# Handing turned one-hots over in two parts, and comparing from PSUM, in a four-layer graph network kernel

## The chip, the cores and the metric

One core of one Trainium2 chip runs the kernel in one launch. The metric is the device time of that launch in microseconds. TensorE (PE), its weight loads (PEld), VectorE (DVE), ScalarE (ACT), GpSimd (POOL) and the DMA queue engine (SP) each work through their own instruction list and meet only at semaphores.

## What is computed

Four graph layers run one after the other over 6,250 nodes of 128 features and 100,000 edges, sorted by their target node. Each layer takes `h = relu(layernorm(x))` and adds its result to `x`.

```python
# layer 1: messages over edges, summed at the source row
messages = softplus([h[row], h[col], edge_attr] @ W1 + b1) @ W2 + b2
aggregated = segment_sum(messages, row)
# layer 3: attention over the edges that enter a node, four heads
alpha = leaky(a_i[row] + a_j[col])
alpha = softmax of alpha over the edges of one col
out = segment_sum(h[col] * alpha, col)
```

Layer 0 is a mean over neighbours with a small network, layer 2 an attention with one head. Neither is touched by the change.

## The kernel before

**Pairs and units.** Edges are cut into tiles of 128 and nodes into blocks of 128. A *pair* is a tile and a block that it touches; there are 830 pairs (840 when filled up). For every pair a 128x128 *one-hot* matrix says which edge belongs to which node of the block. A matmul with a one-hot gathers or sums rows; since a one-hot is needed in both directions, PE also turns it (a transpose with an identity), and ACT copies the turned one-hots from PSUM to SBUF. Five pairs (`H = 5`) make a *unit*.

**Layer 1, second pass.** It has 168 units: `ITERS1 = 28` rounds of a loop with `V = 6` units, and `ring1` has six places for the units' rows. The order on each engine is written out by hand, with a lag for each step. For unit n:

- SP (`message_rows`, L424 to L431) loads five positions from the table `regs` into registers, waits until unit n-6 has been summed (`s_seg1`) and read, and issues five DMAs of message rows.
- DVE (`take_payload`, L1668 and L1669) reads the keys from the landed rows. In the same slot of its list follow `add_pre` of unit n-2 (L1675, L1677), `soft` of unit n-3 (L1682) and `add_up1` of unit n-4 (L1656, five additions into the accumulators).
- POOL (`one_hots1`, L591) makes five one-hots from the keys.
- PE's slot is `turn_hot` of unit n-1 (L882, five transposes), `add_own` of unit n-1 (L895: the turned one-hots times a block of projected nodes, ten instructions), and `sum_up1` of unit n-3 (L907, ten instructions).
- ACT's slot is `turned_hot` of unit n-1 (L1183, 512 columns from one PSUM bank, then L1184, 128 columns from the next) and `soft_tail` of unit n-2 (three passes of 640 columns, L1160 to L1162).

`add_own` waits once, for all five turned one-hots; `s_hot_turned` is raised by the second of the two ACT copies.

**Layer 3's scores.** It has `ITERS3 = 17` rounds. POOL gathers 18 batches of rows in each (L644), in three groups of six; ahead of each group's last gather it copies the next six indices (L625), and it may not run further ahead than `s_got3` says. DVE makes one-hots of five or four tiles (`one_hots3`, L1981, bf16), picks values by a second, narrow one-hot (`select3`: L1990, L1995, L2000) and takes the gathered rows (`take3`, L2005). PE turns the one-hots (L1005) and picks rows with them (L1017); ACT copies the turned one-hots (L1295, L1297). Both comparisons read the row of counts 0, 1, 2, ... from `iota` in SBUF. Layers 0 and 2 have such a row in PSUM for their own one-hots (`counts0`, `counts2`, used at L1479), though layer 0's first rounds still read `iota`.

Of the kernel before, what the change touches and what calls it, by code (L numbers as in the profile page):

```python
# [15 lines left out]
BF16 = mybir.dt.bfloat16  # L16
I32 = mybir.dt.int32
ALU = mybir.AluOpType
ACT = mybir.ActivationFunctionType
AX = mybir.AxisListType.X  # L20

P = 128
# [3 lines left out]
NB = 52  # L26
# [9 lines left out]
H = 5  # L36
# [21 lines left out]
MINE3 = (5, 5, 5, 4, 5, 4)  # L58
# [39 lines left out]
def first(i):  # L98
    return isinstance(i, int) and i == 0
# [25 lines left out]
def gnn_kernel(nc, x, src, dst, edge_attr_128, L0_gnn_W1, L0_gnn_b1, L0_gnn_W2, L0_gnn_b2, L0_gnn_gamma,  # L125
               L0_gnn_beta, L1_gnn_W1, L1_gnn_b1, L1_gnn_W2, L1_gnn_b2, L1_gnn_U1, L1_gnn_ub1, L1_gnn_U2,
               L1_gnn_ub2, L1_gnn_gamma, L1_gnn_beta, L2_gnn_W, L2_gnn_attn, L3_gnn_weight, L3_gnn_att, out):
    with ExitStack() as ctx:
        def sb(name, shape, dt=F32):
            return ctx.enter_context(nc.sbuf_tensor(name, shape, dt))  # L130

        def sem(name):
            return ctx.enter_context(nc.semaphore(name))
# [27 lines left out]
        iota = sb("iota", [P, PAIRS])  # L161
        lane = sb("lane", [P, 1])
        lanes = sb("lanes", [P, CH])
        ident = sb("ident", [P, P])
        ones = sb("ones", [P, P])
        identb = sb("identb", [P, P], BF16)
# [37 lines left out]
        PS = [ctx.enter_context(nc.psum_tensor(f"PS{k}", [P, 512], F32)) for k in range(8)]  # L204


        counts0, counts2 = PS[7][:, 0:P], PS[4][:, 0:P]
        tpos_late = PS[6][:, 0:R * BLOCKS].rearrange("p (t h) -> p t h", h=BLOCKS)


# [6 lines left out]
        def spread_ps(h, q, n=1):  # L217

            at = NB * 4 * (q % 2)
            return PS[3 * h + q // 2][:, at:at + n * NB * 4]  # L220

        def turn_ps(q):
# [7 lines left out]
        hot1 = [a[:, h * H:h * H + H, :] for a in (onehot, edge) for h in range(2)] + [  # L230
            a.rearrange("p (q e) -> p q e", e=P) for a in (dst_rel[:, 0:H * P], src_idx[:, 0:H * P].bitcast(F32))]
        soft1 = (lnp[:, :, :], lnq[:, :, :])

        def hot_turn_ps(q):
            return PS[4 + q // 4][:, P * (q % 4):P * (q % 4) + P]

        def own_ps(q):
            return PS[6 + q // 4][:, D * (q % 4):D * (q % 4) + D]

        def pre_ps(h, q):  # L240
# [64 lines left out]
        hi_oh = ctw[:, 4704:4704 + H * NB].rearrange("p (r b) -> p r b", b=NB)  # L305
# [6 lines left out]
        onehotb = onehot[:, 0:H, :].rearrange("p a f -> p (a f)").bitcast(BF16).rearrange("p (r f) -> p r f", f=P)  # L312
# [58 lines left out]
        s_hot_turn, s_hot_turned, s_own, s_soft = (sem(n) for n in ("s_hot_turn", "s_hot_turned", "s_own", "s_soft"))  # L371
# [22 lines left out]
        s_oh3, s_turn3, s_turned3, s_sel3, s_took3 = (  # L394
            sem(n) for n in ("s_oh3", "s_turn3", "s_turned3", "s_sel3", "s_took3"))
# [14 lines left out]
        def blocks_of(row, parity, k):  # L410

            row += 32 * parity
            return regs[row:row + 1, bass.ds(STRIDE * k, H)]
# [244 lines left out]
        def _(pe):  # L658
# [216 lines left out]
            def turn_hot(i, u):  # L875

                n = V * i + u
                pe.wait_ge(s_oh1s, n + 1)
                if not (first(i) and u == 0):
                    pe.wait_ge(s_hot_turned, n)  # L880
                for q in range(H):
                    last = nc.tensor.transpose(hot_turn_ps(q), hot1[u][:, q, :], ident[:, :])  # L882
                last.then_inc(s_hot_turn, 1)

            def add_own(i, u):

                n, h = V * i + u, u % 2
                _, blocks = nc.values_load_multi_w_load_instructions(
                    blocks_of(64, u % 2, V // 2 * i + u // 2), engines=[mybir.EngineType.PE], min_val=0,
                    max_val=BLOCKS - 1, skip_runtime_bounds_check_because=IN_RANGE)  # L890
                pe.wait_ge(s_hot_turned, n + 1)
                if not (first(i) and u == 0):
                    pe.wait_ge(s_sum1, n)
                for q in range(H):
                    last = nc.tensor.matmul(own_ps(q), tw[:, (h * H + q) * P:(h * H + q + 1) * P],  # L895
                                            Hn[:, bass.ds(blocks[q], 1), :].rearrange("p a f -> p (a f)"),
                                            start=True, stop=True)
                last.then_inc(s_own, 1)
# [12 lines left out]
            def messages1(i):  # L911
                for u in range(V):
                    for of, lag in ((turn_hot, 1), (add_own, 1), (sum_up1, 3)):
                        at = earlier(i, u, lag)
                        if at:
                            of(*at)
# [81 lines left out]
            def turn3(i, u):  # L998

                n = V * i + u  # L1000
                pe.wait_ge(s_oh3, n + 1)
                if not (first(i) and u == 0):
                    pe.wait_ge(s_turned3, n)
                for q in range(MINE3[u]):
                    last = nc.tensor.matmul(PS[6 + q // 4][:, q % 4 * P:q % 4 * P + P], onehotb[:, u % 2 * H + q, :],  # L1005
                                            identb[:, :], start=True, stop=True)
                last.then_inc(s_turn3, 1)

            def pick3(i, u):
# [34 lines left out]
        def _(act):  # L1044
# [132 lines left out]
            def turned_hot(i, u):  # L1177

                n, to = V * i + u, tw[:, u % 2 * H * P:(u % 2 + 1) * H * P]
                act.wait_ge(s_hot_turn, n + 1)  # L1180
                if not (first(i) and u < 2):
                    act.wait_ge(s_own, n - 1)
                nc.scalar.activation(to[:, 0:512], PS[4][:, :], ACT.Copy)  # L1183
                nc.scalar.activation(to[:, 512:640], PS[5][:, 0:P], ACT.Copy).then_inc(s_hot_turned, 1)  # L1184

            def soft_tail(i, u):

# [100 lines left out]
            def turned3(i, u):  # L1288

                n, h = V * i + u, u % 2  # L1290
                act.wait_ge(s_turn3, n + 1)
                if not (first(i) and u < 2):
                    act.wait_ge(s_sel3, n - 1)
                to = twb[:, h * H:h * H + H, :].rearrange("p r f -> p (r f)")
                last = nc.scalar.activation(to[:, 0:512], PS[6][:, :], ACT.Copy)  # L1295
                if MINE3[u] > 4:
                    last = nc.scalar.activation(to[:, 512:640], PS[7][:, 0:P], ACT.Copy)  # L1297
                last.then_inc(s_turned3, 1)

            def scores(i):  # L1300
                for u in range(V):
# [7 lines left out]
        def _(dve):  # L1309
            done = Tally(dve, s_dve)  # L1310

            def step(ins):

                done(ins)
                done.wait()

            v = nc.vector
# [65 lines left out]
            for c in range(CH):  # L1383
                last = v.tensor_scalar(sel[:, c, :], kpair, lanes[:, c:c + 1], None, ALU.is_equal)
# [154 lines left out]
            for c in range(CH):  # L1539
                last = v.tensor_scalar(sel[:, c, :], kpair, lanes[:, c:c + 1], None, ALU.is_equal)  # L1540
# [10 lines left out]
            for half in range(2):  # L1551
                part = slice(half * HP, half * HP + HP)
# [412 lines left out]
            step(v.tensor_scalar(join4, join01, -1.0, 1e38, ALU.add, ALU.mult))  # L1965
            v.tensor_scalar(whole4, whole01, -1.0, 1e38, ALU.add, ALU.mult).then_inc(s_carry, 1)
            dve.wait_ge(s_carryp, 1)
            v.memset(whole_row[:, P:P + 1], -1e38)
            for k, to in enumerate((whole_row[:, 0:P], join_row, ends_row)):
                step(v.tensor_copy(to, PS[5][0:4, P * k:P * k + P]))  # L1970
# [4 lines left out]
            def one_hots3(i, u):  # L1975

                n, w = V * i + u, MINE3[u]
                if not (first(i) and u < 2):
                    dve.wait_ge(s_turn3, n - 1)
                to = onehotb[:, u % 2 * H:u % 2 * H + w, :]  # L1980
                v.tensor_tensor(to, iota[:, 0:P].unsqueeze(1).to_broadcast([P, w, P]),  # L1981
                                lo3[:, bass.ds(FETCHED + PICK3 * i + sum(MINE3[:u]), w)].unsqueeze(2)
                                .to_broadcast([P, w, P]), ALU.is_equal).then_inc(s_oh3, 1)

            def select3(i, u):

                n, w = V * i + u, MINE3[u]
                at = FETCHED + PICK3 * i + sum(MINE3[:u])
                done.wait()
                step(v.tensor_tensor(hi_oh[:, 0:w, :], iota[:, 0:NB].unsqueeze(1).to_broadcast([P, w, NB]),  # L1990
                                     hi3[:, bass.ds(at, w)].unsqueeze(2).to_broadcast([P, w, NB]), ALU.is_equal))
                dve.wait_ge(s_sel3, n + 1)
                for q in range(0, w, 2):
                    m = min(2, w - q)
                    last = v.tensor_tensor(picked[:, q:q + m], spread_ps(u % 2, q, m).rearrange(  # L1995
                        "p (q f b) -> p q f b", q=m, f=4), hi_oh[:, q:q + m, :].unsqueeze(2).to_broadcast([P, m, 4, NB]),
                        ALU.mult)
                last.then_inc(s_took3, 1)
                dve.wait_ge(s_took3, n + 1)
                done(v.tensor_reduce(SI[:, bass.ds(at, w), :], picked[:, 0:w], AX, ALU.add))  # L2000
# [63 lines left out]
            for c in range(4):  # L2064
                last = v.scalar_tensor_tensor(UP[:, :, c], pref01, got4[:, c:c + 1], UP[:, :, c], ALU.mult, ALU.add)
# [5 lines left out]
            for g in range(LAST):  # L2071
                part = slice(LAST * g, LAST * g + LAST)
# [34 lines left out]
```

## Time and profile before

| | us |
|---|---|
| median of 3 runs | 5229.5 (5221.4 to 5231.23) |
| the profiled execution | 5222.65 |
| its span, first to last instruction | 5220.8 |
| layer 1, first pass (1423 to 2523) | 1100 |
| layer 1, second pass (2523 to 3213) | 690 |
| layer 2, edges (3441 to 4525) | 1084 |
| layer 3, scores (4667 to 5069) | 402 |

PE is busy for 55% of the span, DVE for 58%, ACT for 27%, POOL for 67%; the mean granted clock of PE is 0.726 of full speed. A busy share over the whole span mixes stages that are held up by different engines, so the stages are read one by one: which wait comes last in each, and how long each engine's own work is without its waits. Times in the trace are from the span's start.

### The profile page before, as it was taken

Reading aid. Unit: us, or ns where it says so; the run is one execution under the profiler, and the core shown is the slowest. Engines: PE = TensorE matmul, PEld = TensorE weight load, DVE = VectorE, ACT = ScalarE, POOL = GpSimd, SP = SyncE. Lnnn points to the kernel's source line nnn. Section 1 sums busy time; section 2 is a strip of 40 time slices with the busy share of each in tenths; the row PEclk is TensorE's granted clock in tenths of the full one; section 3 lists DMA queues with packets and bytes.
Section 4 is the critical chain, followed back from the end, with each engine's and each line's share of the span. In section 5 each row is a group of like instructions: output and inputs, shape, how many; then the busy total and the mean of one; then the engine's idle time right before and its main releaser. Section 6 shows DMA issues by size and latency. Waiting matters only on the chain.

```text
span 5220.8 us, 89010 instructions
## 1 busy us (share of the span) xinstructions
PE 2872.9 (55%) x17829; PEld 2415.3 (46%) x17830; DVE 3040.1 (58%) x8966; ACT 1402.0 (27%) x3758; POOL 3511.0 (67%) x4307
## 2 busy tenths in 40 slices
PE   5655545541566666666677776255555555345540
PEld 1444444430366666666567676234444444334430
DVE  6755555558522222222577776756666666648995
ACT  1000000000322222222477775143333333331110
POOL 1677777771077777777788884047777777457763
PEclk6766666665798888888899998665555555568785
DMA  2111111110033333333333331022222222210001
GB/s 66 40 51 52 52 52 52 52 52 14 6 100 99 100 99 100 99 100 99 81 84 85 84 85 39 4 64 52 52 52 52 52 53 52 32 30 3 3 3 38
DMA packets 361935, 298.03 MB, mean 57 GB/s; under 512 B 82916, under 2 KB 320180, under 8 KB 361510
## 3 DMA queue, kind: packets, MB, share of 16 engines
q0 software_dynamic: 92960, 164.77, 12.3%
q1 hardware_dynamic: 264836, 131.56, 9.9%
q10 hardware_dynamic: 4098, 1.25, 0.1%
q8 instruction: 13, 0.21, 0.0%
q14 instruction: 28, 0.23, 0.0%
HBM read 230.88 MB, written 69.68 MB: 58 GB/s over the span
## 4 chain that ended last, share of the span: by engine, by line
POOL 36%; issue 26%; PE 16%; DVE 9%; DMA 6%; ACT 3%; POOLq 2%; DVEq 1%; SPq 1%; ACTq 0%
POOL mrow L541 11%; POOL rows L541 11%; DMA messages<-mrow,pidx 6%; POOL messages L577 5%; POOL edge L644 5%; PE PS L895 4%; PE PS L907 4%; PE PS L882 2%; POOL idxs L517 1%; PE PS L805 1%; POOL mrow L652 1%; ACT turned L1184 1%; PE PS L681 1%; DVE mrow L1404 1%; POOL pidx L517 1%
## 5 line engine op out<-in xcount | busy, mean ns | idle before, releaser
L577 POOL DMA_INDIRECT messages<-mrow,pidx x830 | 816.0, 983 | 331.6 <-issue 249.5
L541 POOL DMA_INDIRECT rows<-table,idxs x840 | 805.8, 959 | 257.7 <-issue 203.5
L541 POOL DMA_INDIRECT mrow<-table,idxs x830 | 794.9, 958 | 229.3 <-issue 202.4
L828 PE MATMUL PS<-ident,onehot 128*128 128x128 f32 x830 | 234.0, 315 | 380.1 <-DVE onehot L1479 370.3
L1612 DVE TENSOR_SCALAR mrow<-pay 128x10 f32 (+1 forms) x166 | 27.3, 164 | 710.0 <-DMA messages<-mrow,pidx 710.0
L1471 DVE TENSOR_TENSOR ACC<-ACC,PS 128x129 f32 x830 | 240.2, 289 | 334.2 <-PE PS L731 232.0
L1479 DVE TENSOR_TENSOR onehot<-PS,dst_rel 128x640 f32<-128x640 f32 x474 | 387.4, 817 | 11.5
L644 POOL DMA_INDIRECT edge<-table,idxs x306 | 294.2, 961 | 86.6 <-issue 77.6
L895 PE MATMUL PS<-Hn,turned 128*128 x1680 | 233.5, 287 | 163.6 <-ACT turned L1184 163.6
L828 PEld LDWEIGHTS PS<-ident,onehot 128*128 128x128 f32 x830 | 130.7, 157 | 409.9 <-DVE onehot L1479 201.0
L731 PE MATMUL PS<-rows,onehot 128*128 128x129 f32 x840 | 171.5, 375 | 232.4 <-DMA rows<-table,idxs 163.1
L1857 DVE SCALAR_TENSOR_TENSOR lnp<-iota,dst_rel,BT 128x128 f32<-128x128 f32 x845 | 295.9, 351 | 2.1 <-issue 1.2
L895 PEld LDWEIGHTS PS<-Hn,turned 128*128 128x128 f32 x1680 | 202.2, 193 | 203.1 <-issue 203.1
L731 PE MATMUL PS<-mrow,onehot 128*128 128x129 f32 x820 | 165.0, 371 | 226.2 <-DMA mrow<-table,idxs 169.6
L731 PEld LDWEIGHTS PS<-rows,onehot 128*128 128x128 f32 x840 | 151.4, 274 | 245.4 <-issue 231.2
L731 PEld LDWEIGHTS PS<-mrow,onehot 128*128 128x128 f32 x820 | 145.5, 270 | 238.5 <-issue 230.4
L1118 ACT ACTIVATE ACC<-ACC 128x6656 f32<-128x6656 f32 x1 | 5.8, 5762 | 908.2 <-DVE ACC L1519 908.2
L871 PE MATMUL PS<-rows,onehot 128*128 128x130 f32 x840 | 211.5, 438 | 61.3 <-ACT rows L1258 36.5
L871 PE MATMUL PS<-mrow,onehot 128*128 128x130 f32 x840 | 211.4, 438 | 40.3 <-ACT mrow L1258 24.0
L829 PE MATMUL PS<-ident,edge 128*128 128x128 f32 x830 | 230.7, 310 | 0.0
L1173 ACT ACTIVATE turned<-PS 128x512 f32<-128x512 f32 (+1 forms) x249 | 113.1, 527 | 435.1 <-PE PS L829 429.1
L871 PEld LDWEIGHTS PS<-rows,onehot 128*128 128x128 f32 x840 | 187.8, 332 | 84.2 <-issue 84.2
(464 smaller groups left out, 8561.1 us busy)
## 6 DMA issues: line engine op xcount, KB each, us to landing
edge<-in_edge_attr_dram SPq DMA_DIRECT2D x830, 64.0 KB
rows<-messages SPq DMA_DIRECT2D x280, 66.0 KB
mrow<-messages SPq DMA_DIRECT2D x280, 66.0 KB, 1.9
pay<-messages SPq DMA_DIRECT2D x280, 66.0 KB, 1.9
rows<-table,idxs POOLq DMA_INDIRECT x840
mrow<-table,idxs POOLq DMA_INDIRECT x830
messages<-mrow,pidx POOLq DMA_INDIRECT x830
edge<-table,idxs POOLq DMA_INDIRECT x306, 2.3
```

The costliest lines, as they stand in the source:

```text
L541: nc.gpsimd.indirect_dma_start(rings[h // 2][:, j % R, 0:width], None, table[:, :], bass.IndirectOffsetOnAxis(idxs[:, j:j + 1], 0)).then_i ...
L577: nc.gpsimd.indirect_dma_start(messages[:, :], bass.IndirectOffsetOnAxis(pidx[:, j:j + 1], 0), mrow[:, j, :], None, bounds_check=E - 1, oo ...
L644: nc.gpsimd.indirect_dma_start(g8[:, j, :], None, table3[:, :], bass.IndirectOffsetOnAxis(idxs[:, j:j + 1], 0)).then_inc(s_row3[k], 16)
L731: last = nc.tensor.matmul(seg_ps(h, q), onehot[:, h * H + q, :], (rows, mrow)[r][:, h * H + q, 0:129], start=True, stop=True)
L828: nc.tensor.transpose(turn_ps(q)[:, 0:P], onehot[:, h * H + q, :], ident[:, :])
L829: last = nc.tensor.transpose(turn_ps(q)[:, P:2 * P], edge[:, h * H + q, :], ident[:, :])
L871: last = nc.tensor.matmul(seg_ps(h, q, 130), onehot[:, h * H + q, :], (rows, mrow)[u // 2][:, h * H + q, 0:130], start=True, stop=True)
L895: last = nc.tensor.matmul(own_ps(q), tw[:, (h * H + q) * P:(h * H + q + 1) * P], Hn[:, bass.ds(blocks[q], 1), :].rearrange("p a f -> p (a ...
L907: last = nc.tensor.matmul(seg_ps(h, q), hot1[u][:, q, :], ring1[u][:, q, 0:129], start=True, stop=True)
L1471: last = v.tensor_tensor(to, to, seg_ps(h, q), ALU.add)
L1479: v.tensor_tensor(onehot[:, h * H:h * H + H, :], counts[:, 0:P].unsqueeze(1).to_broadcast([P, H, P]), keys.unsqueeze(2).to_broadcast([P, H ...
L1857: done(v.scalar_tensor_tensor(lnp[:, q, :], iota[:, 0:P], src_relS[:, bass.ds(H * n + q, 1)], BT[:, bass.ds(blocks[q], 1), :].rearrange("p ...
```

## The change

In layer 1's second pass the five turned one-hots lie three in one PSUM bank and two in the next, where they lay four and one. PE raises `s_hot_turn` after the third transpose and after the fifth, ACT copies 384 and then 256 columns and raises `s_hot_turned` after each, and `add_own` waits for the first part ahead of its first matmul and for the second part ahead of its fourth.

In layer 3 the row of counts is copied once into PSUM (`counts3`), and both comparisons, `one_hots3` and `select3`, read it there. Its place was used by the fifth turned one-hot; so the turned one-hots become bf16 in PSUM, all in one bank, by a transpose in place of a matmul with the identity, and one ACT copy takes all of them.

```diff
@@ -204,7 +204,8 @@
         PS = [ctx.enter_context(nc.psum_tensor(f"PS{k}", [P, 512], F32)) for k in range(8)]
 
 
-        counts0, counts2 = PS[7][:, 0:P], PS[4][:, 0:P]
+        counts0, counts2, counts3 = PS[7][:, 0:P], PS[4][:, 0:P], PS[7][:, 0:P]
+        turned3_ps = PS[6][:, 0:H * P // 2].bitcast(BF16)
         tpos_late = PS[6][:, 0:R * BLOCKS].rearrange("p (t h) -> p t h", h=BLOCKS)
 
 
@@ -232,7 +233,7 @@
         soft1 = (lnp[:, :, :], lnq[:, :, :])
 
         def hot_turn_ps(q):
-            return PS[4 + q // 4][:, P * (q % 4):P * (q % 4) + P]
+            return PS[4 + q // 3][:, P * (q % 3):P * (q % 3) + P]
 
         def own_ps(q):
             return PS[6 + q // 4][:, D * (q % 4):D * (q % 4) + D]
@@ -877,10 +878,11 @@
                 n = V * i + u
                 pe.wait_ge(s_oh1s, n + 1)
                 if not (first(i) and u == 0):
-                    pe.wait_ge(s_hot_turned, n)
-                for q in range(H):
-                    last = nc.tensor.transpose(hot_turn_ps(q), hot1[u][:, q, :], ident[:, :])
-                last.then_inc(s_hot_turn, 1)
+                    pe.wait_ge(s_hot_turned, 2 * n)
+                for part in ((0, 1, 2), (3, 4)):
+                    for q in part:
+                        last = nc.tensor.transpose(hot_turn_ps(q), hot1[u][:, q, :], ident[:, :])
+                    last.then_inc(s_hot_turn, 1)
 
             def add_own(i, u):
 
@@ -888,10 +890,11 @@
                 _, blocks = nc.values_load_multi_w_load_instructions(
                     blocks_of(64, u % 2, V // 2 * i + u // 2), engines=[mybir.EngineType.PE], min_val=0,
                     max_val=BLOCKS - 1, skip_runtime_bounds_check_because=IN_RANGE)
-                pe.wait_ge(s_hot_turned, n + 1)
                 if not (first(i) and u == 0):
                     pe.wait_ge(s_sum1, n)
                 for q in range(H):
+                    if q in (0, 3):
+                        pe.wait_ge(s_hot_turned, 2 * n + 1 + q // 3)
                     last = nc.tensor.matmul(own_ps(q), tw[:, (h * H + q) * P:(h * H + q + 1) * P],
                                             Hn[:, bass.ds(blocks[q], 1), :].rearrange("p a f -> p (a f)"),
                                             start=True, stop=True)
@@ -1002,8 +1005,7 @@
                 if not (first(i) and u == 0):
                     pe.wait_ge(s_turned3, n)
                 for q in range(MINE3[u]):
-                    last = nc.tensor.matmul(PS[6 + q // 4][:, q % 4 * P:q % 4 * P + P], onehotb[:, u % 2 * H + q, :],
-                                            identb[:, :], start=True, stop=True)
+                    last = nc.tensor.transpose(turned3_ps[:, q * P:q * P + P], onehotb[:, u % 2 * H + q, :], identb[:, :])
                 last.then_inc(s_turn3, 1)
 
             def pick3(i, u):
@@ -1177,11 +1179,12 @@
             def turned_hot(i, u):
 
                 n, to = V * i + u, tw[:, u % 2 * H * P:(u % 2 + 1) * H * P]
-                act.wait_ge(s_hot_turn, n + 1)
                 if not (first(i) and u < 2):
                     act.wait_ge(s_own, n - 1)
-                nc.scalar.activation(to[:, 0:512], PS[4][:, :], ACT.Copy)
-                nc.scalar.activation(to[:, 512:640], PS[5][:, 0:P], ACT.Copy).then_inc(s_hot_turned, 1)
+                act.wait_ge(s_hot_turn, 2 * n + 1)
+                nc.scalar.activation(to[:, 0:3 * P], PS[4][:, 0:3 * P], ACT.Copy).then_inc(s_hot_turned, 1)
+                act.wait_ge(s_hot_turn, 2 * n + 2)
+                nc.scalar.activation(to[:, 3 * P:5 * P], PS[5][:, 0:2 * P], ACT.Copy).then_inc(s_hot_turned, 1)
 
             def soft_tail(i, u):
 
@@ -1292,10 +1295,8 @@
                 if not (first(i) and u < 2):
                     act.wait_ge(s_sel3, n - 1)
                 to = twb[:, h * H:h * H + H, :].rearrange("p r f -> p (r f)")
-                last = nc.scalar.activation(to[:, 0:512], PS[6][:, :], ACT.Copy)
-                if MINE3[u] > 4:
-                    last = nc.scalar.activation(to[:, 512:640], PS[7][:, 0:P], ACT.Copy)
-                last.then_inc(s_turned3, 1)
+                n_turned = MINE3[u] * P
+                nc.scalar.activation(to[:, 0:n_turned], turned3_ps[:, 0:n_turned], ACT.Copy).then_inc(s_turned3, 1)
 
             def scores(i):
                 for u in range(V):
@@ -1965,6 +1966,7 @@
             step(v.tensor_scalar(join4, join01, -1.0, 1e38, ALU.add, ALU.mult))
             v.tensor_scalar(whole4, whole01, -1.0, 1e38, ALU.add, ALU.mult).then_inc(s_carry, 1)
             dve.wait_ge(s_carryp, 1)
+            v.tensor_copy(counts3, iota[:, 0:P])
             v.memset(whole_row[:, P:P + 1], -1e38)
             for k, to in enumerate((whole_row[:, 0:P], join_row, ends_row)):
                 step(v.tensor_copy(to, PS[5][0:4, P * k:P * k + P]))
@@ -1978,7 +1980,7 @@
                 if not (first(i) and u < 2):
                     dve.wait_ge(s_turn3, n - 1)
                 to = onehotb[:, u % 2 * H:u % 2 * H + w, :]
-                v.tensor_tensor(to, iota[:, 0:P].unsqueeze(1).to_broadcast([P, w, P]),
+                v.tensor_tensor(to, counts3.unsqueeze(1).to_broadcast([P, w, P]),
                                 lo3[:, bass.ds(FETCHED + PICK3 * i + sum(MINE3[:u]), w)].unsqueeze(2)
                                 .to_broadcast([P, w, P]), ALU.is_equal).then_inc(s_oh3, 1)
 
@@ -1987,7 +1989,7 @@
                 n, w = V * i + u, MINE3[u]
                 at = FETCHED + PICK3 * i + sum(MINE3[:u])
                 done.wait()
-                step(v.tensor_tensor(hi_oh[:, 0:w, :], iota[:, 0:NB].unsqueeze(1).to_broadcast([P, w, NB]),
+                step(v.tensor_tensor(hi_oh[:, 0:w, :], counts3[:, 0:NB].unsqueeze(1).to_broadcast([P, w, NB]),
                                      hi3[:, bass.ds(at, w)].unsqueeze(2).to_broadcast([P, w, NB]), ALU.is_equal))
                 dve.wait_ge(s_sel3, n + 1)
                 for q in range(0, w, 2):
```

## Rows read from the trace of the kernel before

**Rows 1.** Stages: us; PE, PEld, DVE, ACT, POOL busy; clock; DMA share; GB/s

```profile
2523.00:3213.00 690.00, 516.34 (x4200) 476.11 (x4200) 504.12 (x1681) 481.02 (x840) 568.63 (x840) 0.98 0.35 82
...
4667.00:5069.00 402.00, 212.58 (x1867) 174.80 (x1868) 357.78 (x619) 72.10 (x167) 313.68 (x357) 0.81 0.08 7
```

**Rows 2.** Waits in layer 1's second pass: total us, times, longest

```profile
PE PS L895 <- ACT turned L1184: 163.6, 168, 2.4
...
DVE key L1668 <- DMA rows<-messages: 9.1, 3, 5.6
```

**Rows 3.** Timeline of one unit of that pass: start us, us, engine, line

```profile
2903.94 0.71 PE L882 MATMUL PS<-ident,edge 128*128 128x128 f32 x5
...
2904.68 0.60 ACT L1183 ACTIVATE turned<-PS 128x512 f32<-128x512 f32 x1 [1.06 <-PE PS L882]
...
2905.18 0.27 ACT L1184 ACTIVATE turned<-PS 128x128 f32<-128x128 f32 x1
...
2905.59 1.38 PE L895 MATMUL PS<-Hn,turned 128*128 x10 [0.94 <-ACT turned L1184]
...
2906.80 1.28 PE L907 MATMUL PS<-rows,onehot 128*128 128x129 f32 x10
...
2907.92 0.71 PE L882 MATMUL PS<-ident,dst_rel 128*128 128x128 f32 x5
```

**Rows 4.** SP in that pass: its waits, its DMA issues, its register loads

```profile
SPq L431 <- PE PS L907: 23.8, 58, 0.7
...
2908.25 2.40 SPq L431 DMA_DIRECT2D rows<-messages  x5
...
2912.23 2.40 SPq L431 DMA_DIRECT2D mrow<-messages  x5
...
L424 SPq TENSOR_LOAD <-regs x1: 1080/1080/1080, 2910.8 to 2910.8; - x1
...
L424 SPq TENSOR_LOAD <-regs x1: 517/517/517, 2774.7 to 2774.7; - x1
...
L431 SPq DMA_DIRECT2D pay<-messages x280: 332/333/667, 2536.8 to 3190.9; - x140
...
DMA to landing us min/median/max: 1.7/1.9/3.3
```

**Rows 5.** POOL in that pass: two units, one round apart

```profile
2886.70 3.48 POOL L591 TENSOR_SCALAR onehot<-iota,key 128x128 f32<-128x128 f32 x5 [1.08 <-DVE payS L1669]
2890.34 3.32 POOL L591 TENSOR_SCALAR onehot<-iota,key 128x128 f32<-128x128 f32 x5 [0.16 <-issue]
...
2910.74 3.48 POOL L591 TENSOR_SCALAR onehot<-iota,key 128x128 f32<-128x128 f32 x5 [1.08 <-DVE payS L1669]
```

**Rows 6.** Timeline of the pass's last unit

```profile
3203.47 1.38 PE L895 MATMUL PS<-Hn,turned 128*128 x10 [2.36 <-ACT turned L1184]
```

**Rows 7.** Layer 3's scores, by group: count, busy us, mean ns, idle before

```profile
L625 POOL COPY idxs<-payS 128x6 int32 x48 | 18.9, 395 | 0.2
```

**Rows 8.** POOL's index copies in layer 0, first and later rounds

```profile
L517 POOL COPY idxs<-src_idx 128x5 int32 x21 | 5.3, 252 | 0.1
...
L517 POOL COPY idxs<-src_idx 128x5 int32 x136 | 26.8, 197 | 0.6
```

**Rows 9.** DVE's waits in layer 3, whole and after its first two rounds

```profile
DVE CT L2005 <- DMA edge<-table,idxs: 21.6, 11, 15.8
...
DVE CT L2005 <- DMA edge<-table,idxs: 2.1, 6, 0.4
```

**Rows 10.** DVE one-hots: layer 3 from SBUF, layer 0 from PSUM

```profile
L1981 DVE TENSOR_TENSOR onehot<-iota,CT 128x640 bf16<-128x640 f32 x68 | 56.0, 824 | 7.3 <-issue 6.6
...
L1479 DVE TENSOR_TENSOR onehot<-PS,dst_rel 128x640 f32<-128x640 f32 x136 | 111.5, 820 | 9.7
```

**Rows 11.** PE in the pass's first units: its matmuls, its clock

```profile
2536.62 2.50 PE L895 MATMUL PS<-Hn,turned 128*128 x10 [0.94 <-ACT turned L1184]
...
2529.80:2538.50 8.70, 6.78 (x29) 5.99 (x30) 1.36 (x6) 3.49 (x7) 6.82 (x12) 0.50 0.40 90
```

## The prediction, made before the changed kernel was run

> **What bounds the kernel now.** I read the stages first, then in the two that the change touches the waits, then a timeline of one repeat, then each engine's own list without its waits. The two stages are layer 1's second pass (690 us) and layer 3's scores (402 us) [rows 1].
>
> In the second pass the waits show a ring of two: PE waits 163.6 us for ACT's second copy, in each of 168 units [rows 2], and ACT waits 1.06 us of a unit for PE's transposes [rows 3]. One unit [rows 3]: the five transposes start at 2903.94, ACT's copy at 2904.68 (0.29 us after the fifth transpose, which starts at +0.45), the 128-column copy runs 2905.18 to 2905.45, PE's next matmul starts at 2905.59, 0.14 later. Ten own matmuls take 1.21 us to issue (2905.59 to 2906.80), ten sums 1.12 (to 2907.92), five transposes 0.56. So a unit is 3.98 us, of which 1.09 is PE with nothing to do while it waits for ACT. A whole round of six units is 24.04 us (2886.70 to 2910.74 [rows 5]), since two of its six take 0.08 more; 4.007 us per unit.
>
> What would be next? POOL's six units take 20.37 us of a round, and between two units with nothing to wait for lie 0.16 us (3.48 from 2886.70, then 2890.34 [rows 5]). With five such gaps and a round's end of 0.16 to 1.08 it needs 21.3 to 22.3 us a round. And SP, which no busy share shows: five DMAs take 2.40 us, and one unit's issue started at 2908.25, the next at 2912.23, though the register load between them (1.08) began 0.15 after the last DMA [rows 4]. From the load's end to the first DMA are 0.34 us, register work and two semaphores. That unit is 3.98 us long, as long as PE's, with almost no waiting in it. SP waited for PE in 58 of 168 units, 23.8 us in all [rows 4]. So SP's own list is 24.04 - 23.8/28 = 23.19 us a round, 3.87 a unit. It runs only 3.5% faster than the pass does now.
>
> In layer 3 POOL's gathers follow each other without a wait, and DVE waits only 2.1 us for them after its first two rounds, 21.6 in all, of which 15.8 before the first rows land [rows 9]. Both are the bound.
>
> **The change part by part, second pass.** Transposes: same five. The third starts at +0.22, so ACT starts at +0.51 rather than +0.74. Copies: 512 columns take 0.597 and 128 take 0.272 (0.60 and 0.27 in [rows 3]), 0.85 ns a column; 384 columns take 0.49, 256 take 0.38. Own matmuls: start 0.14 after the first copy, at 0.51 + 0.49 + 0.14 = +1.14 instead of +1.65. Second copy: starts after the first has issued, about +0.90, and ends by +1.30; its matmuls are due at 1.14 + 6 x 0.12 = +1.87, so it is hidden by 0.4 us, and would cost only what exceeds that. The added waits: two semaphores more per unit on ACT and PE. Behind ACT's second wait is the soft tail, which starts 0.2 earlier than now; behind PE's are four matmuls. PE's unit becomes 3.98 - 0.51 = 3.47, a round 21.0 us.
>
> That is less than POOL's 21.3 to 22.3 and well below SP's 23.19. So the round falls to SP's 23.19, and 23.8 us of the pass are what SP can give. Two corrections at the ends. At the end SP is now ahead: its last issue begins at 3190.9 and lands 1.9 later [rows 4], and the last unit's own matmuls start at 3203.47 [rows 6]. Without PE's queue: landed at 3192.8 - 23.8 = 3169.0; keys 0.3, signal 0.3, one-hots 3.4 give 3173.0. The unit ahead is 3.9 earlier (3169.1); own matmuls done +2.5, DVE's addition 0.9, ACT's soft tail, which comes ahead of the last copy, 2.2: 3174.7; copy and signal 0.6: 3175.3. That is 28.1 before 3203.47, so 4.3 more. At the start about 1 us of SP's waits stays, since PE starts slowly there. Sum: -23.8 - 4.3 + 1.1 = **-27 us**.
>
> Is SP's own time fixed? Its register load takes 1.07 us in six of eight successive units and 0.52 in two: in the eight from 2774.7 it is 517 and 518 ns, then six times 1063 to 1075, then 527 again ([rows 4] show one short and one long), and this pattern holds for the pass whether SP waits afterwards or not. The five words lie 20 bytes further every second unit, which would give such a period; I take the duration as belonging to the place read, not to traffic.
>
> The Trainium skill, "DMA: Bandwidth & Descriptors", section "Latency and other measured facts", gives a register load from a tensor a floor of about 600 ns. The short loads of the trace lie at it, six in eight do not; by the page's figure for all of them SP would drop out as the bound and POOL's list would set the round, which is the first rival. I go by the rows.
>
> **Layer 3.** Removed: matmuls with the identity, and one of two ACT copies. PE and ACT wait for DVE's one-hots there, ACT is busy 72 of 402 us [rows 1], so both edits cost and give nothing; if that cover were gone they would be worth the 0.27 us of a copy. Added: one copy into PSUM, under 0.3 us. Changed: 204 comparisons of DVE read PSUM. For 128x640 the row from SBUF is 824 ns, the row from PSUM (fp32 out, layer 0) 820 [rows 10]; no row has bf16 out with counts in PSUM. Bounds: 0 to -0.01 us each by these, +0.06 each by a general start cost, that is -2 to +12 us. I take 0. What moves is POOL: its index copies take 395 ns here [rows 7], 252 in layer 0 while that layer compares from SBUF and 197 once it compares from PSUM [rows 8]. 48 copies x 0.2 = 9.5 us come off POOL's list. DVE can use of it only its waits for rows: 21.6 - 15.8 = 5.8 us at most, 2.1 at least. **-4 us**.
>
> **Sum.** -27 - 4 = -31. The profiled execution took 5222.65 (span 5220.8, 1.85 around it) and would take 5191.7; it lies 6.8 below the median of 5229.5, from which the prediction is 5198.5. The runs before spread over 10 us, so a change of 0.2% (10 us) is about what a measurement can tell.
>
> **The rivals.**
>
> 1. *POOL sets the pass* (the loads become short or SP overlaps them). For it: two loads in eight are short. Against: the fixed pattern. A round of 21.3 to 22.3: 24.04 - 21.8 = 2.2 x 28 = -62, with layer 3 -66: 5164. Chance 0.10.
> 2. *Half the gain.* DVE reads keys of unit n ahead of its addition for unit n-2; today it waits for rows there 3 times in `rows` [rows 2], and with SP as bound it waits in every unit. I find 3.0 us of DVE work in 3.87, so slack, but if a late key also delays PE's sums, SP's places come free later. -8 to -20: about 5215. Chance 0.10.
> 3. *No change*: a second hidden chain as long as SP's. Against it: SP's 23.8 us of waits are real and for PE. Within 10 us of 5229.5. Chance 0.05.
> 4. *Slower, by PE's clock.* The pass has a granted clock of 0.98 (2.4 GHz). At its start, after a long idle, it was 0.50 (1.2 GHz), and ten own matmuls took 2.50 us, not 1.38 [rows 11]. A unit at that level would be about 2.89 + 0.6 longer in all, 2.5 us over SP's. It outweighs the gain from 12 of 168 units on. Against it: PE's idle per unit falls from 1.09 to 0.98. If a quarter of the units ran so: +105 - 31, 5300. Chance 0.03.
>
> My own case, SP sets the pass: 0.72, with 5189 to 5208 (layer 3 from -12 to +4, SP's waits used up by 20 to 28 us, and the spread of runs).
>
> Faster by over 0.2%: 0.72 + 0.10 + two thirds of rival 2 + half of the small rest = 0.89. Within: 0.07. Slower: 0.04, rival 4 and DVE's comparisons costing 0.15 us more each. The range for 8 in 10 takes the first case and most of rival 2, and the upper end of DVE's cost: 5184 to 5216.
>
> **What would show it.** PE's matmul starts 1.14 after the first transpose where its one-hots are there in time; ACT's two copies 0.49 and 0.38; SP no longer waits for PE's sums (below 3 us), its loads stay 1.07 and 0.52; PE and POOL instead wait for one-hots and keys, DVE for rows in most units; the pass is 663 us. In layer 3 the index copies fall to 0.20 and POOL begins to wait for DVE. Wrong would be: SP's loads at 0.52 throughout, a pass below 645, or DVE's comparisons above 0.85 us.

## The result and the profile after

The changed kernel takes 5181.37 us (median of 4 runs, 5176.34 to 5183.61), against 5226.16 (4 runs) for the kernel before on the same chip: ratio 0.9913, 95% interval 0.9896 to 0.993. The forecast was 5198 with a range of 5184 to 5216. It had the sign and the bound of the pass right and the gain too small, so that the median lies 2.6 us below its range: 31 us forecast, 45 by the medians, 39.0 between the two profiled executions (5222.65 and 5183.61).

The start times of the same instructions in both traces show where the 39.0 us lie (us):

| stretch | before | after | difference | forecast |
|---|---|---|---|---|
| start to the pass's first DMA issue | 2522.22 | 2520.55 | -1.67 | 0 |
| first to last DMA issue of the pass | 668.64 | 644.90 | -23.74 | -23.8 + 1.1 |
| last DMA issue to the last addition | 21.53 | 17.27 | -4.26 | -4.3 |
| last addition to layer 3's first gather | 1455.21 | 1459.27 | +4.06 | 0 |
| layer 3, first to last gather | 398.63 | 385.17 | -13.46 | -4 |
| from there to the end | 154.59 | 154.63 | +0.04 | 0 |

The second pass first. Its waits in the kernel after, as those of [rows 2] and [rows 4] (engine, line, what for: us, times, longest):

```profile
ACT turned L1185 <- PE PS L884: 182.5, 167, 30.6
...
PE PS L898 <- ACT turned L1185: 69.8, 150, 2.0
DVE key L1669 <- DMA rows<-messages: 59.0, 50, 5.4
...
DVE key L1669 <- DMA mrow<-messages: 42.6, 46, 4.0
DVE key L1669 <- DMA pay<-messages: 37.5, 46, 2.0
POOL onehot L592 <- DVE payS L1670: 31.6, 42, 6.7
PE PS L884 <- POOL onehot L592: 22.9, 38, 12.1
```

PE waits 69.8 us for ACT where it waited 163.6 [rows 2]. SP has no row left (23.8 us before [rows 4]); instead DVE waits for landed rows in 142 units (50 + 46 + 46), where it did so in 5 (3 for `rows` [rows 2], 2 for `mrow`). So the pass goes at SP's pace. The chain of work that ended last in 2900 to 2925, by line, says it outright, with SP's two kinds of load there (start, us, what; SP issues the DMAs in L432 and loads its registers in L425):

```profile
by line: SPq L432 51.2%; SPq L425 26.8%; issue 20.6%; SPq L429 0.8%; SPq L90 0.6%; SPq L430 0.5%
...
2915.95 1.07 SPq L425
2919.87 0.52 SPq L425
2923.22 0.52 SPq L425
```

The chain runs through SP alone, and the loads keep the pattern of [rows 4]. One unit's ring, as in [rows 3]:

```profile
2902.09 0.76 PE L884 MATMUL PS<-ident,onehot 128*128 128x128 f32 x5
2902.12 3.45 POOL L592 TENSOR_SCALAR edge<-iota,key 128x128 f32<-128x128 f32 x5 [0.17 <-PE PS L910]
2902.67 0.49 ACT L1185 ACTIVATE turned<-PS 128x384 f32<-128x384 f32 x1 [0.76 <-PE PS L884]
2903.05 0.38 ACT L1187 ACTIVATE turned<-PS 128x256 f32<-128x256 f32 x1
2903.30 1.38 PE L898 MATMUL PS<-Hn,turned 128*128 x10 [0.45 <-ACT turned L1185]
...
2905.71 0.76 PE L884 MATMUL PS<-ident,edge 128*128 128x128 f32 x5
```

PE's own matmuls start 1.21 us after the first transpose, where 1.65 stood before.

Layer 3, by group, as in [rows 7] and [rows 10], and POOL's and DVE's waits of [rows 9]:

```profile
L645 POOL DMA_INDIRECT edge<-table,idxs x306 | 290.2, 948 | 86.5 <-issue 74.5 <-POOL idxs L626 9.0 <-DVE CT L2007 3.0
L1983 DVE TENSOR_TENSOR onehot<-PS,CT 128x640 bf16<-128x640 f32 x66 | 54.0, 818 | 4.1 <-issue 4.0
...
L1299 ACT ACTIVATE turned<-PS 128x640 bf16<-128x640 bf16 x66 | 46.4, 703 | 221.2 <-PE PS L1008 221.2
...
L626 POOL COPY idxs<-payS 128x6 int32 x48 | 9.4, 197 | 0.2
```

```profile
DVE CT L2007 <- DMA edge<-table,idxs: 15.5, 4, 13.9
...
POOL edge L645 <- DVE CT L2007: 3.0, 10, 0.3
```

DVE's one-hot of 640 columns takes 818 ns (824 before), POOL's index copy 197 (395 before [rows 7]), and POOL's 306 gathers sum to 290.2 us (294.2 before). POOL begins to wait for DVE a little. A round, from its first gather to the next one's, was 23.50 us on the mean of rounds 4 to 16 and is 22.72 to 22.77 in every round; DVE falls in step with that.

Of the +4.06 us, 2.5 lie in layer 1's update, right behind the pass, in code that the change does not touch; the other 1.5 are spread over what follows, up to the first gather. The windows from the pass's last addition to the `node_mean` result, in the kernel before, the changed kernel, and two experiments below that run the same code there (us; PE, PEld, DVE, ACT, POOL busy; granted clock):

```profile
3212.69:3307.70 95.01, 58.23 (x312) 52.08 (x312) 52.17 (x108) 40.02 (x66) 0.00 (x0) 0.73 0.00 0
```

```profile
3183.02:3280.56 97.54, 59.30 (x312) 53.03 (x312) 52.30 (x108) 40.02 (x66) 0.00 (x0) 0.73 0.00 0
```

```profile
3185.05:3277.37 92.32, 55.06 (x312) 49.27 (x312) 51.97 (x108) 40.03 (x66) 0.00 (x0) 0.76 0.00 0
```

```profile
3114.87:3204.62 89.75, 52.14 (x312) 46.23 (x312) 51.79 (x108) 40.02 (x66) 0.00 (x0) 0.79 0.00 0
```

DVE and ACT do the same work in nearly the same time everywhere; PE's busy time falls where the granted clock is higher, 58.2 us at 0.73 and 52.1 at 0.79. Between the first two windows the clock is the same to two digits, and PE's busy time differs by 1.1 of the 2.5 us. Over all traces the stretch takes 92.7 to 95.0 us in the three with the pass as before and 89.8 to 100.4 in the eight with the changed pass (five of them 99.7 to 100.4, clock 0.71 to 0.72). So this stretch alone moves a single trace by up to 10 us, with the same code in it and the clock as the one thing seen to differ; whether the changed pass makes the lower clock likelier is not settled (the three have a mean of 94.0 us, the eight of 97.5).

### The profile page after: what moved, and what is told of

It reads as the page before. It is cut to its first block, busy times and chain, and to the rows that moved or that the text cites. A ratio compares the mean times of both kernels' runs of the same rounds, so it can differ in the third digit from the quotient of the medians.

```text
span 5181.8 us, 89157 instructions
## 1 busy us (share of the span) xinstructions
PE 2899.7 (56%) x17829; PEld 2421.5 (47%) x17830; DVE 3017.5 (58%) x8967; ACT 1400.6 (27%) x3690; POOL 3503.0 (68%) x4307
## 4 chain that ended last, share of the span: by engine, by line
POOL 34%; issue 27%; DVE 11%; SPq 10%; PE 7%; DMA 6%; POOLq 2%; ACT 2%; DVEq 1%; ACTq 0%
POOL mrow L542 12%; POOL rows L542 11%; SPq L432 6%; DMA messages<-mrow,pidx 5%; POOL messages L578 5%; SPq L425 3%; POOL edge L645 3%; POOL idxs L518 1%; PE PS L806 1%; POOL mrow L653 1%; PE PS L842 1%; PE PS L844 1%; DVE CT L1997 1%; PE PS L682 1%; DVE mrow L1405 1%
## 5 line engine op out<-in xcount | busy, mean ns | idle before, releaser
L645 POOL DMA_INDIRECT edge<-table,idxs x306 | 290.2, 948 | 86.5 <-issue 74.5
L898 PE MATMUL PS<-Hn,turned 128*128 x1680 | 232.4, 286 | 84.6 <-ACT turned L1185 69.8
L732 PEld LDWEIGHTS PS<-rows,onehot 128*128 128x128 f32 x840 | 154.8, 279 | 243.1 <-issue 230.0
L1175 ACT ACTIVATE rows<-PS 128x512 f32<-128x512 f32 (+1 forms) x249 | 113.1, 527 | 429.9 <-PE PS L830 414.0
```

The costliest lines, as they stand in the source:

```text
L645: nc.gpsimd.indirect_dma_start(g8[:, j, :], None, table3[:, :], bass.IndirectOffsetOnAxis(idxs[:, j:j + 1], 0)).then_inc(s_row3[k], 16)
L732: last = nc.tensor.matmul(seg_ps(h, q), onehot[:, h * H + q, :], (rows, mrow)[r][:, h * H + q, 0:129], start=True, stop=True)
```

## The experiments

**Each half of the change alone.** The pass alone is the kernel before with:

```diff
-            return PS[4 + q // 4][:, P * (q % 4):P * (q % 4) + P]
+            return PS[4 + q // 3][:, P * (q % 3):P * (q % 3) + P]
...
-                nc.scalar.activation(to[:, 0:512], PS[4][:, :], ACT.Copy)
+                nc.scalar.activation(to[:, 0:3 * P], PS[4][:, 0:3 * P], ACT.Copy).then_inc(s_hot_turned, 1)
```

and the waits that belong to it; layer 3 alone is the kernel before with `counts3`, the bf16 transposes and the one ACT copy.

> The kernel before with the second pass's part alone: the turned one-hots handed over three and two; layer 3 as before. My theory, SP's own list sets the pass: from SP's first issue to its last 645 us (before 668.6, changed kernel 644.9), from there to the last addition 17.3 (before 21.5), no wait of SP for PE's sums, and layer 3's gathers over 398.6 us as before. Ratio to the kernel before 0.9946 (28 us less). Rival, the two parts share something (layer 3 gains from where the pass ends, or the pass from layer 3's edit): a ratio below 0.993 or above 0.996.

> The kernel before with layer 3's part alone: counts in PSUM for both comparisons, turned one-hots as bf16 in one bank. Theory: POOL paces layer 3, so that all of its list's shortening counts: first to last gather 385.2 us instead of 398.6, rounds of 22.72 us instead of 23.5, index copies 197 ns instead of 395, ratio 0.9974 (13.4 us less). The prediction's step, DVE can use only its visible waits: 2 to 6 us less, ratio about 0.999.

The pass alone: 5196.57 us, ratio 0.9953 (0.9939 to 0.9966), first to last issue 644.6, layer 3 at 399.8. Layer 3 alone: 5205.48, ratio 0.9968 (0.9956 to 0.998), the pass at 667.5, layer 3 at 385.6 with rounds of 22.75. Their product is 0.9921, against 0.9913 for the whole: within the noise the two add up, and each is where the table has it. Layer 3's interval, 10 to 23 us, excludes the 4 of the forecast.

**Is it the place that a register load reads?** The five words of a unit lie 20 bytes behind those of the one before. This copies the table once, into one with a step of eight words, in the changed kernel and in the kernel before. (Laid out so from the start it would need more SBUF than is left: 3,328 bytes of a partition for a later tensor, where 2,496 would be free.)

```diff
+            for row in (64, 96):
+                v.tensor_copy(places8[row:row + 1, :].rearrange("p (k q) -> p k q", q=STRIDE)[:, :, 0:H],
+                              regs[row:row + 1, PLACES_AT:PLACES_AT + H * (UNITS // 2)].rearrange("p (k q) -> p k q", q=H))
...
-                    places_of(64, u % 2, V // 2 * i + u // 2), engines=[mybir.EngineType.SP], min_val=0, max_val=LASTBASE,
+                    places8[64 + 32 * (u % 2):65 + 32 * (u % 2), bass.ds(STRIDE * (V // 2 * i + u // 2), H)],
+                    engines=[mybir.EngineType.SP], min_val=0, max_val=LASTBASE,
```

> The changed kernel, with the positions of the second pass copied once, ahead of the pass, into a table in which each unit's five words begin at a multiple of 32 bytes (one DVE copy for each of two rows, under 2 us in all); nothing else differs. Theory: the length of SP's register load belongs to the place that it reads, so all 168 take 0.52 us (now six of eight 1.07, two 0.52: mean 0.93). SP's list falls by 6 x 0.41 = 2.5 us a round, from 23.0 to 20.6, and SP stops being the pass's bound; POOL's list (20.4 us of one-hots and gaps of 0.16 and more, 21.3 to 22.3 a round) takes over. The time from the first to the last DMA issue of the pass falls from 645 to between 595 and 625 us, SP waits again for PE or for places, and the whole is 20 to 48 us below the changed kernel: ratio to the kernel before 0.982 to 0.988. Rival A: the duration belongs to traffic or to the load's order, not to the place: loads stay 1.07 and 0.52, the pass 645, ratio 0.991 to 0.992. Rival B: the loads become short, but another chain is nearly as long as SP's (PE or DVE): less than 10 us, ratio 0.9895 to 0.991.

> The same aligned table of positions in the kernel before, whose one-hots are handed over in one part. Theory: the ring of PE and ACT (3.98 us a unit) is the bound there and SP's list of 3.87 us is only the next one, so shorter loads give nothing: loads 0.52 us throughout, SP's waits grow from 24 us to 24 + 168 x 0.41 = about 93 us, the pass from first to last issue 660 to 669 us, ratio 0.998 to 1.0005. Rival: SP's long loads already cost part of the pass before the change (two of six units in a round took 0.08 more than 3.98): up to 14 x 2 x 0.08 x 2 = 4 us, ratio 0.9985 to 0.999, or more if SP's loads held up more than that.

SP's load in the changed kernel, from the pass's unit 12 on, and in its aligned form over the whole pass (ns min/median/max, first and last start):

```profile
L425 SPq TENSOR_LOAD <-regs x157: 517/1068/1087, 2561.1 to 3162.1; - x157
```

```profile
L427 SPq TENSOR_LOAD <-WA x168: 511/515/731, 2519.4 to 3100.8; - x168
```

Every load but the first is at 0.51 to 0.53 us. The copy also lies in another tensor, so one could lay the gain to that; against it speaks the old table, where in every eight units, over the whole pass, the same two loads are short (0.52 to 0.53 us; the very first, 0.73, apart) and six long (1.06 to 1.09), in the changed kernel and before it. The changed kernel with it: 5126.2 us, ratio 0.9816 (0.9802 to 0.9829), first to last issue 583.4 instead of 644.9. The kernel before with it: 5222.8, ratio 1.0002 (0.9993 to 1.0012), 668.7 instead of 668.6; there SP only waits longer:

```profile
SPq L434 <- PE PS L910: 96.9, 162, 2.1
```

So the same 70 us of SP's list are worth nothing behind the old ring of PE and ACT, and 51 us (by the ratios; 55 by the medians) behind the new one. The chain in 2900 to 2925 of the aligned changed kernel, by line:

```profile
by line: PE PS L901 40.5%; PE PS L913 31.3%; ACT turned L1188 16.0%; PE PS L887 9.6%; issue 4.8%
```

SP is gone from it, and the ring of PE and ACT is back, 3.49 us a unit in this stretch, with PE's own matmuls 1.16 after the first transpose; the forecast's unit was 3.47. The time fell below the bound expected from POOL's gaps (595 to 625): with keys in time POOL has almost no gaps between units, 573.6 us of one-hots in 582. So two engines are at their limit at once, and this trace alone does not say whether the ring or POOL's list holds the pass.

**Which comparison held POOL up?** In the changed kernel, one or both read `iota` in SBUF again:

```diff
-                v.tensor_tensor(to, counts3.unsqueeze(1).to_broadcast([P, w, P]),
+                v.tensor_tensor(to, iota[:, 0:P].unsqueeze(1).to_broadcast([P, w, P]),
...
-                step(v.tensor_tensor(hi_oh[:, 0:w, :], counts3[:, 0:NB].unsqueeze(1).to_broadcast([P, w, NB]),
+                step(v.tensor_tensor(hi_oh[:, 0:w, :], iota[:, 0:NB].unsqueeze(1).to_broadcast([P, w, NB]),
```

> The changed kernel, with both comparisons of layer 3 reading their counts in SBUF again, as before the change; the turned one-hots stay bf16 in one PSUM bank, with one ACT copy. This is layer 3's PE and ACT part alone. Theory (POOL's list paces layer 3, and its index copies are held up by DVE's comparisons from SBUF): index copies 380 to 400 ns again (197 in the changed kernel), rounds 23.3 to 23.8 us (22.72), first to last gather 396 to 400 us (385.2), so PE and ACT give nothing. Rival (the shorter way over PE and ACT gives part of the 13 us): rounds between 22.9 and 23.2 us, with index copies near 395 ns.

> The changed kernel, with one of layer 3's two comparisons reading its counts in SBUF again: the one that makes the one-hots of 640 and 512 columns (825 us x 0.001 each, some 4.5 us of a round of 22.7). The narrow one reads PSUM. Theory: a copy of indices by POOL is held up only while a comparison from SBUF runs on DVE at the same time. With both from SBUF the copies took 395 ns and the round 23.5 us; with both from PSUM 197 ns and 22.72. If only the large comparison matters: copies 300 to 395 ns, rounds 23.0 to 23.5 us, first to last gather 391 to 400 us. Rival: it is the narrow comparison or the other DVE work that holds POOL up: copies stay near 200 ns and rounds at 22.72.

> The changed kernel, with layer 3's narrow comparison alone reading its counts in SBUF (260 and 208 columns, 0.42 and 0.37 us each, six in a round); the large one reads PSUM. Theory, as for the one-hots: the effect on POOL goes with the time in which a comparison from SBUF runs, 2.4 us of a round against 4.5, so rounds 22.75 to 23.1 us and copies 200 to 300 ns, nearer to the changed kernel's. Rival: where the comparison stands in time beside the copies decides, not how long it is: then this one alone, or the other one alone, gives the whole 0.8 us a round.

| counts read from SBUF by | index copy, ns | gather, ns | round | first to last gather | us, one run |
|---|---|---|---|---|---|
| neither (changed kernel) | 197 | 948 | 22.72 | 385.2 | 5183.61 |
| the one-hots | 336 | 959 | 23.25 | 395.1 | 5197.09 |
| the narrow ones | 313 | 962 | 23.39 | 395.1 | 5199.42 |
| both | 422 | 964 | 23.59 | 400.8 | 5203.54 |

With both from SBUF all of layer 3's gain is gone (first to last gather was 398.6 before the change), though the bf16 transposes and the single ACT copy are still there: PE's and ACT's part of the edit gives nothing. Each comparison alone gives most of the loss, so it does not go with how long they run (4.6 and 2.4 us a round): the narrow one missed its expected 22.75 to 23.1. These are one run each, so the stage's own times are what counts. What decides is whether a copy falls into a comparison. It stands in the timelines, first of the kernel before, then of the one with narrow comparisons from SBUF:

```profile
4815.09 0.82 DVE L1981 TENSOR_TENSOR onehot<-iota,CT 128x640 bf16<-128x640 f32 x1
4815.25 0.70 POOL L625 COPY idxs<-payS 128x6 int32 x1
```

```profile
4800.78 0.42 DVE L1992 TENSOR_TENSOR CT<-iota,CT 128x260 f32<-128x260 f32 x1
4800.79 0.46 POOL L626 COPY idxs<-payS 128x6 int32 x1
```

A copy that begins while such a comparison runs ends 0.04 to 0.05 us after it does: 4815.95 against 4815.91, 4801.25 against 4801.20. In the changed kernel a copy in the same position is not held:

```profile
4806.99 0.81 DVE L1983 TENSOR_TENSOR onehot<-PS,CT 128x640 bf16<-128x640 f32 x1
4807.08 0.19 POOL L626 COPY idxs<-payS 128x6 int32 x1
```

The whole stage shows it. In the kernel before, 31 of 52 copies take over 0.22 us, and each of the 31 began while a comparison ran (19 of 19 with the one-hots from SBUF, 30 of 31 with the narrow ones, 38 of 38 with both). In the changed kernel 48 of 52 overlap a comparison, and all take 0.19 to 0.21 us.

**DVE's own round.** The changed kernel, with the first of each six gathers left out, so that three of eighteen batches keep old rows; DVE's list is the same.

```diff
+                        if j == BATCH3 * k:
+                            continue
...
-                dve.wait_ge(s_row3[k], 16 * BATCH3 * (i + 1))
+                dve.wait_ge(s_row3[k], 16 * (BATCH3 - 1) * (i + 1))
```

> The changed kernel, but layer 3's rounds leave out the first gather of each group of six (15 in place of 18 a round), so three of eighteen batches keep old rows and their scores are of those. Everything else, DVE's list above all, is the same. POOL's list falls from 22.7 to about 22.7 - 3 x 0.97 = 19.8 us a round, below DVE's, so that a round shows DVE's own list. Theory (POOL paced layer 3, and DVE's room was larger than its visible waits for rows): rounds 21.0 to 22.5 us. Rival, the prediction's view (DVE's room is only its waits, 2.1 to 5.8 us over 17 rounds): DVE's own round is 23.2 to 23.4 us, which the changed kernel's 22.72 already speaks against; rounds of 22.7 would mean that DVE bounds the changed kernel as much as POOL.

POOL's first four rounds take 19.0 us; then it has run as far ahead as it may and waits for DVE, and from the sixth round on a round is 22.35 us: DVE's own. The waits from 4740 to 4998; DVE has none for rows:

```profile
POOL edge L647 <- issue: 50.7, 151, 1.1
POOL edge L647 <- DVE CT L2009: 36.7, 23, 1.7
DVE CT L2004 <- DVE CT L1999: 12.0, 69, 0.3
```

**Two first, then three.** On the changed kernel with the aligned table:

```diff
-                for part in ((0, 1, 2), (3, 4)):
+                for part in ((0, 1), (2, 3, 4)):
...
-                nc.scalar.activation(to[:, 0:3 * P], PS[4][:, 0:3 * P], ACT.Copy).then_inc(s_hot_turned, 1)
+                nc.scalar.activation(to[:, 0:2 * P], PS[4][:, 0:2 * P], ACT.Copy).then_inc(s_hot_turned, 1)
```

> The changed kernel with the aligned table of positions, and the turned one-hots handed over two and three instead of three and two. With three and two its pass ran at 3.47 us a unit (583.4 us from first to last DMA issue), which is both the ring of PE and ACT (PE and ACT follow each other without a gap in the chain) and nearly POOL's list (573.6 us of one-hots in 582). Theory: with two ahead, the second transpose is issued 0.11 us earlier and ACT's first copy takes 0.38 instead of 0.49, so own matmuls could start 0.22 us earlier in a unit; but the second copy (0.49) then ends 0.15 later than four matmuls are through, and POOL's list allows only 583 - 574 = 10 us in all. So 0 to 10 us less: first to last issue 574 to 583 us, ratio to the kernel before 0.980 to 0.982. Rival: the wait for the longer second copy, and ACT's list, cost more than the early start gives: 584 to 595 us, ratio 0.982 to 0.984.

5113.16 us (5 runs, 5106.98 to 5118.51), ratio 0.9791 (0.9778 to 0.9805); first to last issue 575.0. It is the fastest version of this study, 2.1% below the kernel before. The chain in 2900 to 2925 has changed hands once more:

```profile
by line: SPq L435 59.0%; issue 23.3%; SPq L427 15.9%; SPq L432 0.8%; SPq L90 0.6%; SPq L433 0.5%
```

It was expected at 0.980 to 0.982. The pass gave 8.5 us, as expected, and its end 1.7, of 13.0 by the medians; the rest may be the update behind the pass, where this trace had the 0.79 of granted clock shown above. That a shorter ring shortened the pass speaks for the ring as what held it in the aligned kernel; but POOL's one-hots took less time here too (566 us for 840 of them against 576 for 832), so POOL's part is not excluded.

## Why the prediction was right in the pass and wrong in size

1. **The ring of PE and ACT: right.** Copies of 0.49 and 0.38 us; own matmuls at +1.21 instead of +1.14, since ACT's copy starts at +0.58 and not +0.51. The second copy is hidden. The new ring's 3.47 us a unit could not be seen behind SP; with aligned loads the pass runs at 583.4 / 168 = 3.47, which agrees, though POOL is at its limit there as well.
2. **SP's own list sets the pass: right.** SP's waits of 23.8 us were forecast as what it can give; it gave 23.74 and keeps none. The end gave 4.26 (4.3 forecast). The +1.1 at the start did not come: SP waits nowhere. That the two agree to 0.1 us is in part luck, since with the +1.1 the forecast for this stretch was 22.7.
3. **The load's time belongs to the place read: right**, shown by the aligned table. Rival 1 (the loads are short and POOL sets the pass, 5164) did not happen in the changed kernel. Where the aligned table makes the loads short, the time is 5126, and the round is 20.84 us, not 21.3 to 22.3: the rival counted POOL's gaps of 0.16 as POOL's own, and with keys in time they vanish. Whether POOL or the ring sets that round stays open.
The Trainium skill, "DMA: Bandwidth & Descriptors", section "Latency and other measured facts", gives such a load a floor of about 600 ns. The aligned loads (0.51 to 0.53 us) lie a little under it, the unaligned ones at 1.07; the traces decide.
4. **Rivals 2 to 4 fell.** DVE's waits for rows in 142 units delay nothing that SP needs, for SP has no wait; no second hidden chain was there; the pass's granted clock stayed at 0.99.
5. **Layer 3's size: the step that failed.** "DVE can use of it only its waits for rows: 21.6 - 15.8 = 5.8 us at most, 2.1 at least. -4 us." Measured: -13.46, and -13.0 with layer 3's edit alone. The two prices in it were right: 9.5 us off POOL's copies (18.9 to 9.4), DVE's comparisons nearly unchanged (818 ns against 824). Wrong was the cap. Before the change POOL waited for no other engine in this stage, so it set the round: three copies shorter by 0.198 and eighteen gathers by 0.013 make 0.83 us, and 23.50 - 0.83 = 22.67 (measured 22.72). The gathers' part, 4.0 us in all (294.2 to 290.2), was not in the forecast: they too are held now and then (15 of over 1.0 us before, three of them near 1.55, and none above 0.97 after).
The cap came from reading DVE's waits for rows as all of its room. DVE's own round is 22.35, so it had 23.50 - 22.35 = 1.15 us a round, some 15 us in 13 rounds, where the wait row shows 2.1. The rest hides in two places. One lies behind the wait: the `issue 6.6` of [rows 10], of which the waits of the run that leaves gathers out have none. The likely reason is that DVE's register work for the next one-hot is done while it works, but comes after the wait where there is one; no run tests that alone. From the starts of `take3` to those of the next one-hots a round (mean of rounds 4 to 16) spent 1.02 us, 0.60 after and 0.23 with DVE unheld. From the reductions ahead of them to `take3` it was 3.36, 3.03 and 3.03. Together that is 0.79 + 0.33 = 1.12 of the 1.15.
6. **The rest of the 17 us by which the forecast is too high.** Between the profiled executions it is 8.1 (5191.7 against 5183.61): 9.5 are layer 3, 1.0 the first-to-last stretch of the pass, 1.7 what comes ahead of it, and the +4.1 behind it goes the other way. The other 9 are where a profiled execution lies among its runs. It was forecast 6.8 below the median and lay 2.2 above; 3.3 of that is the median of the kernel before, 5229.5 in the runs shown then and 5226.2 beside the changed kernel.

On what holds POOL up, the Trainium skill, "GPSIMD Engine Reference", section "Key points", says that it shares its SBUF interfaces with VectorE, with contention where a DVE instruction has two inputs in SBUF. The traces agree: the copy ends with such a comparison, and runs at 197 ns once one of the inputs is in PSUM. That section gives no length; here the copy is held up to the end of the comparison (0.70 us in place of 0.20).

## What to carry to other kernels

Ask in each stage which engine waits for nothing: it sets the pace, and what comes off its list is the gain, until the next engine's own list is reached. Take that list from a run in which the engine is unheld, not by subtracting its waits: in layer 3 DVE's waits for rows showed 2.1 us where some 15 were to be had, since part of a wait is booked as issue or sits in the step before. A cost that is free now can be the prize once the bound above it is gone: the aligned table gave nothing before the change and 51 us after it, so test a small fix again after each change of bound.

## What was not expected of the hardware

- A load of five words into registers by SP took 0.51 to 0.53 us from every start at a multiple of 32 bytes of the table (the first load apart). With starts 20 bytes apart, two units on each, six of eight units took 1.07 us. The two short ones recur as multiples of 16 bytes would (every fourth start); no run placed all at 16 alone, and why a start matters is not shown.
- POOL's index copy of 128x6 waited for the end of a DVE comparison with both inputs in SBUF: up to 0.71 us in place of 0.20. Its gathers grew from 0.94 to as much as 1.57 us beside the same comparisons; every gather of over 1.0 us overlaps one.
- POOL's 128x128 one-hots in the second pass are not a fixed price: group means of 698 to 720 ns in the aligned kernel with three and two, 682 to 696 in that with two and three, in the same loop. Behind the means stand two prices. In the aligned kernel from 2523 to 3105 us, 668 of 832 take near 0.60 us. The other 164, about one in a unit, take up to 1.28; each overlaps DVE's `soft`, which reads both its inputs from SBUF, and nearly all end 0.47 us after `soft` does. The changed kernel (148 long ones) and the kernel before (141) show the same. So the list of 20.37 us a round, which the prediction took as POOL's own, holds time in which DVE held it up.
